# A graph layer on one Trainium2 core: seventeen tiles in place of four fetched row by row by SyncE, with row numbers read from SBUF and the zeroing issued between the rows

### What does this kernel compute?

```python
h = silu(edge_scalars @ fc_w1 / sqrt(8)); weight = h @ fc_w2 / 8      # [E, 192]
f_s, f_v = _fctp(xs, xv, node_attr, lin1_w0, lin1_w1)                 # per node
gs, gv = f_s[edge_src], f_v[edge_src]                                 # gather
m0a = gs * ys * w1_;  m0b = sum(gv * yv) * INV3 * w4_
m1a = gs[..., None] * yv * w2_[..., None];  m1b = gv * ys[..., None] * w3_[..., None]
mid = segment_sum(concatenate([m0a, m0b, m1a, m1b]), edge_dst, num_segments=N) / 4   # scatter-add
c_s, c_v = _fctp(mid_s, mid_v, node_attr, lin2_w0, lin2_w1)
angle = 0.1 * (mid_s @ lin3_w) / sqrt(96) * node_attr
x = layernorm(x + cos(angle) * self_connection(x) + sin(angle) * conv)
```

### Which lines change?

More tiles fetched by SyncE.

SyncE now fetches seventeen tiles (the odd tile of each listed pair) and GpSimd gathers the other 374. The row numbers of the seventeen tiles are first brought to SBUF by one DMA, and the registers are loaded from there. The 50 zeroing DMAs are issued three at a time, ahead of each batch of 16 rows, and no longer all ahead of the first fetch. The first loads of the second stage (`load_x_last`, `load_first_x`) are issued between the last fetches.

```diff
-FETCHED = (150, 221, 292, 363)
+FETCHED = tuple(2 * pair + 1 for pair in (26, 42, 62, 75, 89, 102, 116, 128, 140, 149, 157, 165, 172, 179, 184, 189, 193))
+FETCH_SEMS = 6
+LAST_AFTER = (12, 13, 14)
+FIRST_X = (0,) * 14 + (2, 4, 4)
...
+            sp.dma_start(src_rows_sb[:, :, :], src_rows).then_inc(rows_in, 16)
             sp.dma_start(constants_sb[:, :], constants).then_inc(consts, 16)
             sp.wait_ge(zeroed_tile, 1)
-            for c in range(ZEROS):
+            sp.wait_ge(rows_in, 16)
+
+            def zero(c):
+
                 wait(sp, acc_zeroed[c % ZEROING], c // ZEROING * 16)
                 sp.dma_start(acc_z[c, :, :], zeros[:, :]).then_inc(acc_zeroed[c % ZEROING], 16)
-            for z in range(ZEROING):
-                sp.wait_ge(acc_zeroed[z], 16 * len(range(z, ZEROS, ZEROING)))
-
-            def fetch(i):
+
+            def fetch_rows(i, q):
 
                 n = FETCHED[i]
                 g, j = n // 2, n % 2
-                sp.wait_ge(xt_ready, g - X_RING + 1)
-                sp.wait_ge(q_done, g - X_RING + 1)
-                for first in range(0, P, LOAD_REGS):
-                    rows = nc.values_load_multi_w_load_instructions(
-                        src_rows[i:i + 1, first:first + LOAD_REGS], engines=[mybir.EngineType.SP],
-                        min_val=0, max_val=NODES - 1, skip_runtime_bounds_check_because="an edge's source is a node of the graph")[1]
-                    for r, row in enumerate(rows):
-                        p = first + r
-                        sp.dma_start(x_sb[p:p + 1, x_slot(g), j * ROWA:(j + 1) * ROWA], (xa, x_odd)[j][bass.ds(row, 1), :]
-                                     ).then_inc(fetched[i % 2], 16)
-
-            for i in range(len(FETCHED)):
-                fetch(i)
+                rows = nc.values_load_multi_w_load_instructions(
+                    src_rows_sb[q:q + 1, i, :], engines=[mybir.EngineType.SP],
+                    min_val=0, max_val=NODES - 1, skip_runtime_bounds_check_because="an edge's source is a node of the graph")[1]
+                for r, row in enumerate(rows):
+                    p = q * LOAD_REGS + r
+                    sp.dma_start(x_sb[p:p + 1, x_slot(g), j * ROWA:(j + 1) * ROWA], (xa, x_odd)[j][bass.ds(row, 1), :]
+                                 ).then_inc(fetched[i % FETCH_SEMS], 16)
...
-            for b in range(LOADED):
-                load_x_last(b)
-            for b in range(LOADED):
-                load_x(b)
+            zeros_due, first_x = 0, 0
+            for i, n in enumerate(FETCHED):
+                if n // 2 >= X_RING:
+                    sp.wait_ge(xt_ready, n // 2 - X_RING + 1)
+                    sp.wait_ge(q_done, n // 2 - X_RING + 1)
+                for q in range(P // LOAD_REGS):
+                    for c in range(zeros_due, min(zeros_due + ZEROING, ZEROS)):
+                        zero(c)
+                    zeros_due = min(zeros_due + ZEROING, ZEROS)
+                    fetch_rows(i, q)
+                if i in LAST_AFTER:
+                    load_x_last(LAST_AFTER.index(i))
+                for g in range(first_x, first_x + FIRST_X[i]):
+                    load_first_x(g)
+                first_x += FIRST_X[i]
+            for g in range(first_x, BATCHES[LOADED][0]):
+                load_first_x(g)
```

More of the change, by code:

```diff
@@ L98, in wait_gathered @@
             if n // 2 == pair:
-                eng.wait_ge(fetched[i % 2], (i // 2 + 1) * P * 16)
+                eng.wait_ge(fetched[i % FETCH_SEMS], (i // FETCH_SEMS + 1) * P * 16)
     def wait_x(eng, b):
@@ L133, in gnn_program @@
         src_sb = sb("src_sb", [P, NT], i32)
+        src_rows_sb = sb("src_rows_sb", [P // LOAD_REGS, len(FETCHED), LOAD_REGS], i32)
         row_sb = sb("row_sb", [P, NT], i32)
@@ L208, in gnn_program @@
         gathered = [sem(f"gathered{s}") for s in range(GATHER_SEMS)]
-        fetched = [sem(f"fetched{s}") for s in range(2)]
+        fetched = [sem(f"fetched{s}") for s in range(FETCH_SEMS)]
+        rows_in = sem("rows_in")
         src_in = sem("src_in")
@@ L284, in load_x, with load_first_x @@
                 g, count = BATCHES[b]
[L285 to L295, removed]
+                over, groups = BATCHES[b - LOADED]
+                sp.wait_ge(x_added, over + groups)
+                sp.wait_ge(xnt_ready, over + groups)
+                sp.wait_ge(triga_done, b - LOADED + 1)
+                sp.dma_start(xn_sb[:, b % LOADED, 0:count * G, :], batch_rows(xa, b)).then_inc(xn_in[b % LOADED], 16)
+            def load_first_x(g):
+                b, i = LOAD_OF[g]
+                ring_free(XL_COLUMNS + (b * BATCH + i + 1) * G * ROWA)
+                sp.dma_start(xn_sb[:, b, i * G:(i + 1) * G, :], batch_rows(xa, b)[:, i * G:(i + 1) * G, :]
+                             ).then_inc(xn_in[b], 16)
             def load_acc(b):
@@ L1052, in layouts @@
         "src": src_p,
-        "src_rows": np.ascontiguousarray(src_p.T[list(FETCHED)]),
+        "src_rows": np.ascontiguousarray(src_p.T[list(FETCHED)].reshape(len(FETCHED), P // LOAD_REGS, LOAD_REGS).transpose(1, 0, 2)),
         "dst": dst_p,
```

### What did one profiled run look like?

The page is one execution under the profiler, slowest core; times in us unless marked ns, Lnnn a source line. Parts: engine busy times, 40 slices in busy tenths (PEclk is TensorE's granted clock), DMA queues, the critical chain, the costliest instruction groups (busy, mean ns, idle before and its releaser), DMA issues. The chain is left out here.

```text
span 1556.4 us, 30545 instructions
## 1 busy us (share of the span) xinstructions
PE 1261.2 (81%) x8524; PEld 1112.3 (71%) x8524; DVE 932.2 (60%) x4681; ACT 816.8 (52%) x1877; POOL 1282.4 (82%) x1048
## 2 busy tenths in 40 slices
PE   6999999999999677677768777677776718889884
PEld 5888888888888676666667666666666617777774
DVE  4777777777777444444444443543434508999998
ACT  3666666666666343333334333333433404889886
POOL 7777888878888888888888878887878769999997
PEclk9999999999999888888888887888878969999997
DMA  9993444444444444444444444445444557999984
GB/s 369 387 374 92 72 67 69 67 66 69 68 69 65 62 67 60 58 60 67 61 61 61 69 77 76 59 68 82 76 67 75 86 129 305 384 402 406 407 336 178
DMA packets 116998, 220.68 MB, mean 142 GB/s; under 512 B 17856, under 2 KB 78128, under 8 KB 113504
## 3 DMA queue, kind: packets, MB, share of 16 engines
q0 software_dynamic: 74880, 64.18, 30.5%
q1 hardware_dynamic: 30544, 137.16, 22.7%
q10 hardware_dynamic: 11408, 17.39, 3.9%
HBM read 121.34 MB, written 97.32 MB: 140 GB/s over the span
## 5 line engine op out<-in xcount | busy, mean ns | idle before, releaser
L368 POOL DMA_INDIRECT acc<-shared,row_sb x391 | 621.5, 1589 | 135.5 <-issue 107.7
L759 DVE TENSOR_TENSOR shared<-FPT,shared 128x192 f32<-128x192 f32 x196 | 70.1, 358 | 489.2 <-ACT shared L623 486.4
L522 PE MATMUL XTZ<-constants_sb,x_shared 128*128 128x128 f32 x588 | 120.5, 319 | 200.5 <-DMA x_shared<-x_odd,src_sb 200.1
L355 POOL DMA_INDIRECT x_shared<-xa,src_sb x194 | 197.5, 1018 | 59.7 <-issue 37.2
L355 POOL DMA_INDIRECT x_shared<-x_odd,src_sb x193 | 195.8, 1014 | 58.8 <-issue 37.8
L522 PEld LDWEIGHTS XTZ<-constants_sb,x_shared 128*128 128x128 f32 x588 | 67.9, 154 | 229.3 <-DMA x_shared<-x_odd,src_sb 213.7
L631 ACT COPY shared<-XTZ 128x384 f32<-128x384 f32 x196 | 93.9, 479 | 257.8 <-PE XTZ L522 257.4
L481 PE MATMUL OC<-constants_sb,shared 128*128 128x193 f32 x784 | 224.9, 372 | 0.0
L464 PE MATMUL OC<-shared 128*128 128x161 f32 x784 | 195.6, 334 | 2.8 <-ACT shared L595 2.1
L595 ACT ACTIVATE shared<-OC,is_last 128x161 f32<-128x161 f32 x392 | 155.3, 396 | 65.1 <-PE OC L468 31.1
L468 PE MATMUL OC<-shared 128*128 128x161 f32 x782 | 185.8, 322 | 0.0
(11 more groups left out here) (92 smaller groups left out, 2680.7 us busy)
## 6 DMA issues: line engine op xcount, KB each, us to landing
acc<-xnt_zeros SPq DMA_DIRECT2D x50, 644.0 KB, 6.5
out<-shared SPq DMA_DIRECT2D x97, 320.0 KB, 9.7
shared<-acc SPq DMA_DIRECT2D x13, 2254.0 KB, 15.5
x_shared<-xa SPq DMA_DIRECT2D x12, 2254.0 KB, 10.7
dstrow_sb<-dst_rows ACTq DMA_DIRECT2D x49, 288.0 KB
acc<-shared,row_sb POOLq DMA_INDIRECT x391, 3.5
x_shared<-x_last SPq DMA_DIRECT2D x13, 448.0 KB, 10.6
x_shared<-xa SPq DMA_DIRECT2D x14, 322.0 KB, 3.1
```

The costliest lines, as they stand in the source:

```text
L355: pool.indirect_dma_start(out=x_sb[:, slot, j * ROWA:(j + 1) * ROWA], out_offset=None, in_=(xa, x_odd)[j], in_offset=bass.IndirectOffsetOn ...
L368: pool.indirect_dma_start(out=acc, out_offset=bass.IndirectOffsetOnAxis(ap=row_sb[:, t:t + 1], axis=0), in_=comb_sb[:, k % RING, j, :], in ...
L522: last = nc.tensor.transpose(XT[:, b * P:(b + 1) * P], x_sb[:, x_slot(a), column:column + P], ident_sb[:, :])
```

### How fast was the old version?

| what | before |
|---|---|
| median time of three runs | 1559.44 us |
| profiled execution: its own time, its span | 1558.31 us, 1556.4 us |
| TensorE matmul busy, share of the span | 1261.2 us, 81% |
| GpSimd busy, share of the span | 1282.4 us, 82% |
| VectorE, ScalarE busy | 932.2 us, 816.8 us |
| indirect gathers on GpSimd (L355) | 194 + 193, 1018 and 1014 ns each |
| indirect scatters on GpSimd (L368) | 391, 1589 ns each |
| zeroing DMAs on SyncE | 50 of 644.0 KB, 6.5 us to landing |
| TensorE busy from 200 to 350 us, granted clock | 150.00 of 150 us, 1.00 |
| TensorE busy from 650 to 800 us, granted clock | 104.99 of 150 us, 0.83 |

### What was predicted before the run?

The prediction took GpSimd's count of indirect DMAs to bound the edge stage. From 1559.4 us it took 17.2 us for 13 gathers, giving 1542.2 us, and added 1 us for late zeroing: 1543 us, range 1537 to 1558.

### What happened to the run time?

New time over old: 1.0255, so slower.

The changed kernel takes 1601.82 us (median of four runs, 1595.85 to 1603.35) against 1560.11 us before in the same comparison. The ratio is 1.0255, with a 95% interval of 1.0237 to 1.0273: it is 41.7 us slower. The forecast was 1543 us, with a range of 1537 to 1558 us.

What follows compares the result with a forecast made beforehand.

Steps and rivals of the forecast that it cites:

- GpSimd's count of indirect DMAs: Edge stage: GpSimd issues gathers and scatters back to back, so their number sets where the stage ends; 13 gathers are removed.
- The gain of 13 gathers: GpSimd, after 159.2 us: 13 gathers fewer at about 1.32 us each, gap included, save 17.2 us.
- SyncE's time for a tile: SyncE's row fetches: some 63 us a tile, seventeen in 1070 us, before the last fetched pairs are due near 1210 us.
- The way to a slower kernel that was named: SyncE's row fetches: a tile keeps its 76 us, the last fetched pair comes some 85 us late, time near 1600 us.
- the term for the zeroing: Before the first scatter: 17 batches of about 9 us end the zeroing near 150 to 160 us; 1 us added.

### Why was the prediction wrong?

The cause of the outcome is that the zeroing of `acc` ends too late. GpSimd needs it before its first scatter; it waited 54.3 us for it, the first scatter started at 213.1 us where it had started at 159.2 us, and from there to the end of the edge stage GpSimd works nearly back to back, so that nothing makes the delay good. With the zeroing alone put back ahead of the row fetches the kernel took 1545.9 us against 1601.8; with five zeroing DMAs in a batch in place of three, 1545.7 us; with the late zeroing and only four tiles fetched by SyncE, as many as before, 1618.8 us against 1559.6.

Point by point:

- That GpSimd's count of indirect DMAs sets the end of the edge stage was right. With the zeroing put back ahead, its first scatter moved by 54.4 us and the time by 55.9 us, while an idle stretch of 42.5 us on TensorE, in the kernel with the zeroing ahead of the fetches, moved nothing: with five zeroing DMAs in a batch that stretch is absent and the time is the same, 1545.7 against 1545.9 us.
- The gain of 13 gathers was forecast as 17.2 us. It is there, but nearer 14 us. With the zeroing ahead or with five in a batch the kernel is 13.8 and 14.0 us faster than before (8.6 to 15.8 and 11.4 to 18.6 by the intervals); under the late zeroing, seventeen tiles took 16.9 us less than four, 2.4 us of it by an earlier first scatter. In the profiled executions the stretch from the first to the last scatter, 1111.2 us before, shrank by 7.5 us in the changed kernel and by 10.3 to 14.8 us in its three variants with seventeen tiles, while it grew by 5.9 us in the one with four, which has as many gathers as before. Why it differs between these kernels, and why the gain falls short of 17.2 us, stays open.
- SyncE's time for a tile was forecast as 63 us and measured as 63.8 us (11 tiles in 702.2 us): 128 rows of about 0.42 us each, and eight register loads from SBUF. Such a load was put at 1 us without a row to take it from; it took 1.23 us, in place of 1.16 us for a pointer and 1.81 us for the numbers from DRAM. The way to a slower kernel that was named, late row fetches at 76 us a tile, did not happen. TensorE's waits for rows of x are for GpSimd's gathers, as before.
- The step that failed is the term for the zeroing. A batch of three zeroing DMAs, a register load and 16 rows was put at 9 us, so that the zeroing would end at 150 to 160 us, and the loss at 1 us. A batch took 12.6 us, the last zeroing DMA was issued at 204.5 us, and the first scatter came 53.9 us late. The rows (6.5 us) were well sized. The error is in what stands beside them: the register load, put at 1 us, took 3.9 us right behind the zeroing DMAs, and the three zeroing DMAs took 1.8 us to issue. With the load moved ahead of them the load took 1.23 us, but the rows behind the zeroing grew from 6.5 to 8.8 us, and the kernel still took 1588.6 us. So the missing term belongs to the zeroing DMAs: at 9 us a batch about 0.4 us was left for each, and each cost SyncE about 1.55 us, in its own issue and in what stood behind it. With three in a batch that is 4.7 us on top of 8.0 us for a batch without zeroing, with five 7.7 us.
- The structure behind the miss: before, the zeroing was issued as fast as transfers landed, three under way and 6.5 us to landing each, 50 in 113 us. Tied to batches of rows, it is issued as fast as SyncE gets through the rows, though each DMA lands in 4.9 us. The forecast end of the zeroing, 150 to 160 us, lay on the edge of the first scatter's 159.2 us; with hardly any slack there, nearly all of the 3.6 us more in each of seventeen batches went into the time.

The account, in the profiled executions: the first scatter comes 53.9 us later, the stretch from the first to the last scatter is 7.5 us shorter, and what follows the last scatter takes 1.2 us less (284.8 against 286.0 us). That makes the 45.2 us by which the span is longer (1601.6 against 1556.4 us); the medians differ by 41.7 us. Taken from the other kernels, 53.9 us for the late first scatter less some 14 us for the gathers is 40 us.

### What carries over to other kernels?

When work that another engine waits for is issued between small DMAs of the same engine, its rate is set by the length of one round of that loop. Measure what a large DMA costs the issuing engine by the length of the round, for a part of it can fall on the instruction behind it. Multiply the round by the number of rounds, compare it with the time at which the waiting engine gets there, and issue more of it in a round, or all of it first, if little slack is left. A miss there costs its full length when the waiting engine is busy nearly back to back from then on, as GpSimd is here; a wait on an engine with slack can be long and free, as TensorE's 42.5 us.

### What did the runs show of the hardware?

- SyncE's instruction behind three zeroing DMAs of 644 KB is slow, whichever it is: a register load of 16 numbers from SBUF took 3.9 us there and 1.23 us elsewhere, and with the load moved away the 16 row DMAs took 8.8 us and not 6.5. With five such DMAs in a group the load took 3.9 us in the median and up to 4.7 us, and a group after the first took 4.1 to 5.7 us to issue. By the length of the batches, each zeroing DMA costs SyncE about 1.55 us, in groups of three and of five alike. What SyncE waits for there no trace tells.
- Sixteen registers load in 1.23 us from SBUF and in 1.81 us from DRAM, with a pointer load of 1.16 us ahead: 77 and 113 ns a register. The Trainium skill, "Runtime: NRT & Kernel Launch", section "Instruction fetch mechanics", has a register load at about 200 ns a register even in bulk. By it 16 registers would take an estimated 3.2 us. The load from DRAM together with its pointer load, 2.97 us, is near that; the load from SBUF is well below, and there the measurement decides.
- The Trainium skill, "DMA: Bandwidth & Descriptors", section "Anatomy of one DMA — SWDGE (gpsimd) path", says that a semaphore wait happens on the issuing sequencer before the DMA is sent on, and never in the DMA engines. The traces fit: GpSimd stands idle for 54.3 us ahead of its 121st gather, which needs nothing of the zeroing, because the wait for the zeroing stands before it in GpSimd's program; everything behind that wait stands still too.
